# Leaving out twelve matmuls of zeros ahead of the first pick in a recommendation tower

**Trace summary.** One profiled execution on the slowest core, in us unless ns is written; L12 is line 12 of the kernel. 1 busy time (PEld: TensorE's weight loads), 2 busy tenths in 40 slices (PEclk: granted clock), 3 DMA queues, 4 the chain that ended last, 5 costly groups with the idle time before them and its releaser, 6 DMA issues.

```text
span 107.5 us, 1930 instructions; the slowest of 8 cores (105.6 to 107.5 us)
## 1 busy us (share of the span) xinstructions
PE 94.4 (88%) x732; PEld 56.4 (52%) x732; DVE 82.9 (77%) x115; ACT 42.3 (39%) x101; POOL 70.8 (66%) x64
## 2 busy tenths in 40 slices
PE   5977600599999999999999999999999999999992
PEld 2666500233332366446666566666566666456690
DVE  1594999081769993999999979999999994994220
ACT  0210000023959672993019593009593009500142
POOL 0776377401207995399999979999849993894000
PEclk9999985557999999999999999999999999999999
DMA  2998748017999999999999999996200000000000
GB/s 40 174 264 161 150 116 296 8 40 188 277 232 300 287 299 297 322 357 294 308 319 309 309 312 302 310 289 198 84 0 0 0 6 0 0 0 0 0 6 0
DMA packets 6923, 18.42 MB, mean 171 GB/s; under 512 B 2193, under 2 KB 3186, under 8 KB 5762
## 3 DMA queue, kind: packets, MB, share of 16 engines
q1 hardware_dynamic: 4946, 17.88, 56.0%
q10 hardware_dynamic: 1552, 0.31, 2.0%
q0 software_dynamic: 416, 0.11, 1.5%
HBM read 17.70 MB, written 0.59 MB: 170 GB/s over the span
## 4 chain that ended last, share of the span: by engine, by line
PE 52%; POOL 21%; issue 13%; DMA 8%; ACT 3%; SPq 1%; DVE 1%; POOLq 0%
PE acc L663 38%; POOL prod_pool L351 17%; DMA spread<-small 6%; PE bank L710 5%; POOL spread L359 3%; DMA spread<-table,ids_sb 2%; PE acc L761 2%; PE bank L657 1%; ACT x_pool L556 1%; PE bank L754 1%; PE bank L704 1%; PE acc L657 1%; ACT spread L605 1%; PE bank L698 1%; PE bank L751 1%
## 5 line engine op out<-in xcount | busy, mean ns | idle before, releaser
L415 DVE TENSOR_TENSOR prod<-spread,bank 128x512 f32<-128x512 f32 (+1 forms) x67 | 57.7, 925 | 5.0 <-ACT spread L605 2.2
L351 POOL TENSOR_TENSOR prod_pool<-spread,x_pool 128x512 f32<-128x512 f32 x40 | 49.8, 1284 | 13.3 <-ACT x_pool L556 12.6
L663 PE MATMUL acc<-prod,w 128*64 128x256 f32 x392 | 51.2, 382 | 0.6 <-DVE prod L415 0.2
L663 PEld LDWEIGHTS acc<-prod,w 128*64 128x64 f32 x392 | 27.0, 137 | 17.2 <-DVE prod L415 2.9
L663 PE MATMUL acc<-prod_pool,w 128*64 128x256 f32 x184 | 27.6, 382 | 0.4 <-POOL prod_pool L351 0.4
L359 POOL DMA_INDIRECT spread<-table,ids_sb x13 | 12.4, 956 | 7.4 <-issue 3.0
L663 PEld LDWEIGHTS acc<-prod_pool,w 128*64 128x64 f32 x184 | 12.7, 137 | 8.0 <-POOL prod_pool L351 2.0
L710 PE MATMUL bank<-zeros 128*128 128x512 bf16 x19 | 8.5, 631 | 8.8 <-issue 7.6
L537 ACT ACTIVATE bank<-acc 64x256 f32<-64x256 f32 x16 | 5.7, 357 | 22.0 <-PE acc L663 21.8
L556 ACT ACTIVATE x_pool<-acc 64x256 f32<-64x256 f32 x32 | 12.1, 379 | 1.7 <-PE acc L663 1.1
L710 PEld LDWEIGHTS bank<-zeros 128*128 128x128 bf16 x19 | 2.5, 143 | 13.2 <-issue 12.0
(11 more groups left out here) (56 smaller groups left out, 56.7 us busy)
## 6 DMA issues: line engine op xcount, KB each, us to landing
spread<-x_scratch SPq DMA_DIRECT2D x9, 1024.0 KB, 16.8
spread<-x_scratch SPq DMA_DIRECT2D x6, 512.0 KB, 17.7
w<-w SPq DMA_DIRECT2D x2, 512.0 KB
first<-x_scratch SPq DMA_DIRECT2D x3, 256.0 KB, 17.0
x_scratch<-xt SPq DMA_DIRECT2D x3, 192.0 KB, 3.0
spread<-small SPq DMA_DIRECT2D x2, 256.0 KB
w_top<-wt SPq DMA_DIRECT2D x1, 512.0 KB, 16.4
spread<-small SPq DMA_DIRECT2D x1, 480.0 KB
```

The lines of the kernel that those rows point to most:

```text
L351: nc.gpsimd.tensor_tensor(prod_pool[:, k % POOL_SLOTS, :], tiles(u, t, 1)[:, 0, :], other[:, :], ALU.mult).then_inc(pool_ready, 1)
L415: nc.vector.tensor_tensor(prod[:, at * N:(at + count) * N].rearrange("p (t n) -> p t n", n=N), tiles(u, t, count), other.rearrange("p (a n ...
L663: last = nc.tensor.matmul(to[K * blk:K * blk + K, :], w, moving[:, blk * H:(blk + 1) * H], start=start, stop=stop)
```

**Old kernel.**

| | before |
|---|---|
| median of 3 runs | 109.94 us (109.88 to 110.3) |
| the profiled execution | 109.3 us, span 107.5 us on core 7 |
| spans of cores 0 to 7 | 106.3, 105.6, 105.8, 107.3, 106.7, 107.0, 106.8, 107.5 us |
| mean granted TensorE clock of cores 0 to 7 | 0.968, 0.968, 0.968, 0.952, 0.968, 0.952, 0.968, 0.952 |
| busy: PE, VectorE, GpSimd, ScalarE | 88%, 77%, 66%, 39% |
| the zeros (L710), all 19 of core 7 | 8.5 us |

**Task.**

```python
e = stack([tbl_f[ids[:, f]] for f in range(32)], axis=1)   # 1024 x 32 x 16
xk = x0 = e
for W in (W0, W1, W2):                                     # 64 outputs each
    xk = relu(einsum('bmd,bhd,mhk->bkd', x0, xk, W))
    outs.append(sum(xk, axis=2))
h = concatenate([concatenate(outs, axis=1), dense_ctx], axis=1)
h = relu(h @ W_top1 + b_top1)
h = relu(h @ W_top2 + b_top2)
y = h @ W_top3
```

**Patch.** The second group of zeros is no longer issued, and TensorE no longer waits for the second burst there; what waits for the gathers elsewhere is as before. The last group keeps its three matmuls under its new index.

```diff
-WARM = (7, 12, 3)
+WARM = (7, 3)
...
             for g in range(len(GROUPS)):
                 look_up(g)
-            pe.wait_ge(gathered[1], 16 * (BURSTS[1] - BURSTS[0]))
-            stay_warm(bank[4], WARM[1])
             pe.wait_ge(picks_in, 16)
             pe.wait_ge(top_ready, 1)
             pe.wait_ge(rest_ready, 2)
...
-            stay_warm(acc[1][:, :], WARM[2])
+            stay_warm(acc[1][:, :], WARM[1])
```

**Predicted.** TensorE was taken to set the pace from the 21st microsecond; a 0.8 us earlier start against half clock left layer 1 0.6 us later on core 7, core 4 ending level: 110.6 us, range 109.7 to 112.2.

**Outcome.** New time over old: 1.0356, so slower.

The change made the kernel 3.6% slower: the ratio is 1.0356 with a 95% interval of 1.0311 to 1.04. The medians of all 4 runs of each kernel are 113.4 us (112.97 to 113.85) and 109.91 us.

What follows compares the result with a forecast made beforehand.

Steps and rivals of the forecast that it cites:

- Direction: Whole kernel: slower, with chance 0.60, against same 0.30 and faster 0.10.
- Earlier start: First pick on core 7: starts near 24.4 us instead of 25.19, a gain of 0.8 us; core 4 gains nothing.
- The clock's delay: Picks and layer 1 on core 7: half clock from about 24.4 us until 29.9, a delay of 5.5 us.
- The price of the half clock: Eight picks of 0.43 us and five contractions of 0.86 us, to the end of layer 1: 7.7 us at half clock.
- The sum over cores: Layer 1 ends 0.6 us later on core 7; core 4 loses about 1.5 us from a span 0.8 us shorter.
- No slack behind: After layer 1: a delay reaches the end, as later slack is small, a 0.21 us TensorE wait for GpSimd at 47.25.
- The way to "not slower": Clock rises within some 3 us of the picks, ScalarE's copies hide slow picks, earlier start wins 0.4 us: 109.5 us.

**Why the prediction was wrong.**

The main cause of the 3.6%: without the zeros TensorE comes to the picks from standing still, and runs them and layer 1 at half clock for 3.9 to 12.8 us, depending on the core, where before the clock had risen between 1.7 us before and 0.7 us after the first pick. From the first pick to the end of layer 1 took 5.0 to 5.3 us before and 6.5 to 8.6 us after. With the wait alone put back the kernel took 112.7 us (109.15 before on that chip). With the zeros put back in another form at the same place it took 109.4. With the zeros put back about 7 us earlier it took 113.12, as the clock fell again before the picks. So it was neither the wait nor the amount of work, but TensorE's work right ahead of the picks, and the clock that this work had raised.

- **Direction: right.** It was forecast that the picks would start at half clock, that the clock would rise late, and that the loss would exceed the earlier start.
- **Earlier start: right in mechanism.** The pick now starts 0.15 us after x0 is finished, where it had started 0.93 us after it on the slowest core before. Four of the eight cores had started it at 0.15 us already and gained nothing.
- **The clock's delay: the step that failed most.** It was taken as 5.5 us after the first pick, about as long as the zeros had needed on core 7 (from 2.6 to 5.8 us over the eight cores). It was 3.9 to 12.8 us; on the slowest core the rise came only after layer 1, of which 2.2 us of half-clock work had been forecast to run at full clock, in 1.1 us. The zeros read all 128 partitions; layer 1 holds a pair of matmuls that read 32. Twelve zeros matmuls over 32 partitions, 5.38 us of busy TensorE, left the clock at 0.50 on every core and the kernel at 112.94 us; the same ones over 128 lifted it, at 109.4. With that one pair of layer 1 run over 128 partitions, no rise in the profile came later than 6.9 us after the first pick, and the kernel took 111.43 us against 109.33: 2.0% over before in place of 3.6%.
- **The price of the half clock: too low.** Eight picks and five contractions up to the end of layer 1 were put at 7.7 us at half clock. On the four cores after the change whose clock stayed low throughout, they took 8.6 us. On the slowest core the five contractions took 4.9 us from start to start, where five times 0.86 make 4.3: the 0.86 came from the difference between groups of eight and of four records and left out what each group costs besides. Where the clock did rise about as forecast, 5.6 and 5.7 us after the first pick, layer 1 ended 7.3 us after it, not 6.6. On the slowest core the late rise and this price together turned the 6.6 us into 8.6.
- **The sum over cores: too small as well.** The forecast loss of 0.7 us came from core 7, whose own clock had risen only at 25.7, and from a core 4 that would lose 1.5 us but was 0.8 us ahead. From x0 to the core's end took 2.6 us longer in the mean of the eight cores. Even with the clock rising about as soon as forecast (3.8 to 6.9 us, with the pair over 128 partitions), the time was 2.1 us over before. Which cores finish x0 late changes from run to run, and a core that loses 1.5 us or more can be one of them: in the profile after, the slowest core, 1, finished x0 at 25.46 us, 1.2 us later than the slowest core before, and its clock rose only at 35.5. That these two met on one core is chance as far as the runs show.
- **No slack behind: right.** From the end of layer 1 to the end took 77.04 us before and 77.19 after on the slowest cores. In the chain of waits the long stretch of contractions is as long as before and only starts later. Its line in the chain of the kernel before (start us, us, what):

```profile
47.25 32.78 PE acc L663 x296
```

and in the chain of the kernel after:

```profile
51.12 32.78 PE acc L663 x296
```

- **The way to "not slower"**, in which the clock would rise within 3 us of the picks and ScalarE's copies would hide the rest, did not come: the earliest rise was 3.9 us after the first pick, and VectorE waited 4.61 us for layer 1 on the slowest core, 1.49 us before.

The Trainium skill says of this clock, in "TensorE: Matmul & The Clock Gate", section "What's actually happening", that "the default state is throttled, and activity releases the throttle". The traces agree: the clock was 0.50 at the first pick in every kernel that had let TensorE stand ahead of it. But busy time in the profile was not the same as that activity here: 5.38 us of matmuls over 32 partitions, shown as fully busy, released nothing.

**What to carry to other kernels.**

Matmuls of zeros that fill a wait can be worth many times what they cost: here 4 to 5.3 us of them, mostly hidden behind the gathers, saved 3.5 us. Here they paid only where they reached up to the real work; the same ones about 7 us earlier left the kernel at 113.12 us (109.15 before). Price a half clock from rows measured at it: twice the difference of two rows at full clock came out too low here. When the clock is down at the start of a chain, look at the shape of the real work: a step over few partitions can leave the clock low although the busy share reads full, so do not carry the delay of one kind of matmul over to another: 5.5 us was carried over here, and up to 12.8 us came.

**What the runs showed of the hardware that was not expected.**

- Matmuls over 32 partitions did not raise the granted clock in 5.38 us of full busy share, on any of eight cores; with 128 partitions, the same number of matmuls with the same columns raised it on every core, at most 5.9 us after the first of them began.
- fp32 zeros against 64 weight columns lifted the clock as well as bf16 zeros against 128: 109.4 us against 109.15.
- One pair of matmuls over 32 partitions, about 1 us long at half clock, parted the cores: their clocks rose before it or at most 0.3 us after it began, or else 4.0 to 7.3 us after it began, with nothing between on the 32 cores of four profiles. With 128 partitions in its place, a clock that was low at its start rose 1.4 us later; it was the only such core.
- Whether short gaps between the real matmuls also matter, for the 3.8 to 6.9 us that remain, was not tried.
